# New step lists for the six queues of a four-layer graph network on eight cores

## The diff under test

Only the table `ORDER` differs. Every step is in the new lists once, as in the old; no step, tile, size or semaphore is changed. Nearly all lists move a little; what the text below speaks of are the loads, the first steps of each engine, and two other places. Cut to those:

```diff
 "SP":
-  load_bv3, load_folded 0, load_adjT 0, load_folded 1, load_adjT 1, load_Wv0T, load_xT 0, load_xT 1, load_WdownT,
-  load_adjT 2, load_adjT 3, load_xT 2, load_WoT, load_xT 3, load_rows, load_W2, load_x 0, load_WupT, load_x 1, ...
+  load_bv3, load_adjT 0, load_adjT 1, load_folded 0, load_folded 1, load_adjT 2, load_Wv0T, load_WdownT, load_xT 0,
+  load_xT 1, load_xT 2, load_xT 3, load_adjT 3, load_x 0, load_WoT, load_rows, load_W3, load_x 1, load_x 2, load_W2, ...
 "PE":
-  keep_busy 0, keep_busy 1, set_att, gram 0, set_vec, keep_busy 2, keep_busy 3, gram_turn 0, gram 1, att_v 0,
-  gram_turn 1, set_down, gram 2, att_v 1, set_wo, att_t 0, att_t 1, gram 3, att_scores 0, gram_turn 2,
-  att_scores 1, gram_turn 3, att_v 2, att_v 3, att_out_high 0, att_out_high 1, att_out 0, att_out 1, ...
+  keep_busy 0, keep_busy 1, keep_busy 2, gram 0, keep_busy 3, set_att, set_vec, gram_turn 0, gram 1, gram 2,
+  set_down, gram_turn 1, att_v 0, att_v 1, att_t 0, att_t 1, set_wo, att_scores 0, gram_turn 2, gram 3,
+  att_scores 1, att_v 2, gram_turn 3, att_out_high 0, att_out_high 1, att_out 0, att_v 3, att_out 1, ...
-  ... last_ctx0, last_ctx1, last_wo_high0, ...        (last_add1 before mha_wo_high 2)
+  ... last_ctx0, last_add1, last_ctx1, last_wo_high0, ...
 "DVE":
-  set_key_bias, set_rep, set_bias, set_reps, incidence 0, incidence 1, degrees 0, set_column, rest_att,
-  gram_scale 0, set_vec, rest_Wv0T, degrees 1, gram_scale 1, incidence 2, incidence 3, set_down, set_wo, ...
+  set_bias, set_reps, set_rep, incidence 0, incidence 1, degrees 0, gram_scale 0, incidence 2, rest_att,
+  set_vec, set_column, rest_Wv0T, degrees 1, gram_scale 1, set_down, incidence 3, degrees 2, gram_scale 2, ...
 "ACT":
-  high_att, x_high 0, high_Wv0T, x_high 1, gram_turn 0, adj_high 0, gram_turn 1, att_v 0, ...
-  ... gram_turn 3, adj_high 1, high_W1, e0_high 0, e0_high 1, ...
+  adj_high 0, high_att, high_Wv0T, adj_high 1, gram_turn 0, x_high 0, x_high 1, x_high 2, gram_turn 1, att_v 0, ...
+  ... e0_high 0, e0_high 1, high_W1, gram_turn 3, high_W2, high_W3, ...
 "POOL":
-  x_rest 0, x_rest 1, x_rest 2, x_rest 3, v0_rest 0, v0_rest 1, x_bias 0, e0_rest 0, ...   (adj_rest 0 later)
-  ... hyper_down 3, mha_div10 0, y2_rest 3, x1_bias 3, ...
+  adj_rest 0, adj_rest 1, x_rest 0, x_rest 1, v0_rest 0, x_rest 2, v0_rest 1, x_rest 3, x_bias 0, e0_rest 0, ...
+  ... hyper_down 3, x1_bias 3, y2_rest 3, mha_div01 0, ...
```

More of the change, by code:

```diff
@@ L73 @@
 ORDER = {
[L74 to L79, removed]
[6 rows of a table removed]
[L86 to L94, removed]
[9 rows of a table removed]
@@ L104 @@
[L104 to L107, removed]
[11 rows of a table removed]
-        ("hyper_down", 1), ("hyper_down", 2), ("hyper_y", 1), ("rest_WoT", 0), ("hyper_x", 3), ("hyper_y", 2),
[18 rows of a table removed]
@@ L138 @@
-    "ACT": [("high_att", 0), ("x_high", 0), ("high_Wv0T", 0), ("x_high", 1), ("gram_turn", 0), ("adj_high", 0),
-        ("gram_turn", 1), ("att_v", 0), ("v0_high", 0), ("x_high", 2), ("att_v", 1), ("v0_high", 1), ("x_high", 3),
-        ("att_t", 0), ("att_t", 1), ("att_exp", 0), ("gram_turn", 2), ("att_exp", 1), ("gram_turn", 3),
-        ("adj_high", 1), ("high_W1", 0), ("e0_high", 0), ("e0_high", 1), ("adj_high", 2), ("att_v", 2), ("att_v", 3),
-        ("v0_high", 2), ("high_W2", 0), ("high_W3", 0), ("att_t", 2), ("att_t", 3), ("att_exp", 2), ("att_exp", 3),
[8 rows of a table removed]
-        ("squares0", 2), ("squares1", 2), ("mha_xt", 0), ("gm_high", 3), ("mha_q", 0), ("y2_high", 1), ("hyper_x", 3),
[9 rows of a table removed]
@@ L161 @@
-    "POOL": [("x_rest", 0), ("x_rest", 1), ("x_rest", 2), ("x_rest", 3), ("v0_rest", 0), ("v0_rest", 1),
[4 rows of a table removed]
-        ("adj_rest", 3), ("x1_stats", 1), ("x1_stats", 2), ("hyper_down", 0), ("gm_rest", 0), ("gm_rest", 1),
[7 rows of a table removed]
+    "PE": [("keep_busy", 0), ("keep_busy", 1), ("keep_busy", 2), ("gram", 0), ("keep_busy", 3), ("set_att", 0),
+        ("set_vec", 0), ("gram_turn", 0), ("gram", 1), ("gram", 2), ("set_down", 0), ("gram_turn", 1), ("att_v", 0),
+        ("att_v", 1), ("att_t", 0), ("att_t", 1), ("set_wo", 0), ("att_scores", 0), ("gram_turn", 2), ("gram", 3),
+        ("att_scores", 1), ("att_v", 2), ("gram_turn", 3), ("att_out_high", 0), ("att_out_high", 1), ("att_out", 0),
+        ("att_v", 3), ("att_out", 1), ("att_t", 2), ("att_t", 3), ("att_scores", 2), ("att_scores", 3), ("gcn_ax", 0),
[9 rows of a table added]
+        ("hyper_out_high", 0), ("hyper_up_high", 2), ("hyper_up01", 2), ("hyper_out", 0), ("hyper_up23", 2),
+        ("hyper_down_high", 1), ("hyper_down", 1), ("hyper_down_high", 2), ("hyper_x", 3), ("mha_xt", 0),
+        ("hyper_down", 2), ("hyper_square", 1), ("hyper_square", 2), ("mha_qk_high", 0), ("mha_qk01", 0),
+        ("mha_qk23", 0), ("mha_v", 0), ("hyper_out_high", 1), ("hyper_out", 1), ("hyper_up_high", 3),
+        ("hyper_up01", 3), ("hyper_up23", 3), ("mha_scores0", 0), ("mha_xt", 1), ("hyper_out_high", 2),
+        ("hyper_out", 2), ("hyper_down_high", 3), ("mha_scores1", 0), ("mha_qk_high", 1), ("mha_qk01", 1),
+        ("mha_qk23", 1), ("hyper_down", 3), ("hyper_square", 3), ("mha_v", 1), ("mha_xt", 2), ("mha_turn00", 0),
+        ("mha_scores0", 1), ("mha_qk_high", 2), ("mha_qk01", 2), ("hyper_out_high", 3), ("hyper_out", 3),
[5 rows of a table added]
+        ("mha_wo_high", 1), ("mha_wo", 1), ("mha_ctx", 2), ("mha_turn00", 3), ("mha_wo_high", 2), ("mha_turn01", 3),
+        ("mha_wo", 2), ("mha_turn10", 3), ("mha_turn11", 3), ("last_ctx0", 3), ("last_add1", 3), ("last_ctx1", 3),
+        ("last_wo_high0", 3), ("last_wo0", 3), ("last_wo_high1", 3), ("last_wo1", 3)],
@@ new lines @@
+    "DVE": [("set_bias", 0), ("set_reps", 0), ("set_rep", 0), ("incidence", 0), ("incidence", 1), ("degrees", 0),
+        ("gram_scale", 0), ("incidence", 2), ("rest_att", 0), ("set_vec", 0), ("set_column", 0), ("rest_Wv0T", 0),
+        ("degrees", 1), ("gram_scale", 1), ("set_down", 0), ("incidence", 3), ("degrees", 2), ("gram_scale", 2),
+        ("set_wo", 0), ("degrees", 3), ("gram_scale", 3), ("att_exp", 0), ("att_exp", 1), ("rest_W1", 0),
[10 rows of a table added]
+        ("x1_norm", 3), ("x2_norm", 0), ("square_sum", 1), ("square_sum", 2), ("mha_xt", 0), ("hyper_down", 1),
+        ("hyper_down", 2), ("hyper_y", 1), ("hyper_y", 2), ("hyper_x", 3), ("hyper_out", 1), ("x2_means", 1),
[18 rows of a table added]
@@ new lines @@
+    "ACT": [("adj_high", 0), ("high_att", 0), ("high_Wv0T", 0), ("adj_high", 1), ("gram_turn", 0), ("x_high", 0),
+        ("x_high", 1), ("x_high", 2), ("gram_turn", 1), ("att_v", 0), ("v0_high", 0), ("att_v", 1), ("x_high", 3),
+        ("v0_high", 1), ("att_t", 0), ("att_t", 1), ("gram_turn", 2), ("att_exp", 0), ("att_exp", 1), ("e0_high", 0),
+        ("e0_high", 1), ("high_W1", 0), ("gram_turn", 3), ("high_W2", 0), ("high_W3", 0), ("att_v", 2),
+        ("adj_high", 2), ("adj_high", 3), ("att_v", 3), ("v0_high", 2), ("att_t", 2), ("att_t", 3), ("v0_high", 3),
+        ("att_exp", 2), ("att_exp", 3), ("e0_high", 2), ("gcn_ax", 0), ("gcn_ax", 1), ("e0_high", 3), ("gcn_1", 0),
[7 rows of a table added]
+        ("squares1", 2), ("mha_xt", 0), ("hyper_x", 3), ("gm_high", 2), ("gm_high", 3), ("mha_q", 0), ("y2_high", 1),
[3 rows of a table added]
+        ("mha_exp11", 0), ("mha_exp00", 1), ("mha_q", 2), ("mha_exp01", 1), ("mha_k", 2), ("mha_v", 2), ("mha_xt", 3),
[5 rows of a table added]
@@ L174 @@
+    "POOL": [("adj_rest", 0), ("adj_rest", 1), ("x_rest", 0), ("x_rest", 1), ("v0_rest", 0), ("x_rest", 2),
+        ("v0_rest", 1), ("x_rest", 3), ("x_bias", 0), ("e0_rest", 0), ("e0_rest", 1), ("x_bias", 1), ("x_bias", 2),
[11 rows of a table added]
         ("mha_div10", 3), ("x3_stats0", 1), ("x3_stats1", 1), ("x3_stats0", 2), ("x3_stats1", 2), ("x3_stats0", 3),
         ("x3_stats1", 3)],
-    "SP": [("load_bv3", 0), ("load_folded", 0), ("load_adjT", 0), ("load_folded", 1), ("load_adjT", 1),
-        ("load_Wv0T", 0), ("load_xT", 0), ("load_xT", 1), ("load_WdownT", 0), ("load_adjT", 2), ("load_adjT", 3),
-        ("load_xT", 2), ("load_WoT", 0), ("load_xT", 3), ("load_rows", 0), ("load_W2", 0), ("load_x", 0),
-        ("load_WupT", 0), ("load_x", 1), ("load_x", 2), ("load_Wqk3T", 0), ("load_W3", 0), ("load_x", 3),
+    "SP": [("load_bv3", 0), ("load_adjT", 0), ("load_adjT", 1), ("load_folded", 0), ("load_folded", 1),
+        ("load_adjT", 2), ("load_Wv0T", 0), ("load_WdownT", 0), ("load_xT", 0), ("load_xT", 1), ("load_xT", 2),
+        ("load_xT", 3), ("load_adjT", 3), ("load_x", 0), ("load_WoT", 0), ("load_rows", 0), ("load_W3", 0),
+        ("load_x", 1), ("load_x", 2), ("load_W2", 0), ("load_x", 3), ("load_Wqk3T", 0), ("load_WupT", 0),
```

## What the kernel has to compute

```python
# layer 0: attention weighted by the adjacency matrix
query, keyt, value = x @ Wq.T + bq, x @ Wk.T + bk, x @ Wv.T + bv
weight = adj * exp(einsum('bqd,bkd->bqk', query, keyt))
x = layernorm(x + (weight / weight.sum(2, keepdims=True)) @ value)
# layer 1: three graph convolutions, relu after the first two
h = relu(adj @ (x @ W1) + b1)
h = relu(adj @ (h @ W2) + b2)
x = layernorm(x + adj @ (h @ W3) + b3)
# layer 2: two hypergraph convolutions, H = (adj != 0)
h = layernorm2(relu(Dn * (H @ (Be * (H.T-like sum of x @ Wup.T))) + bup))   # gamma, beta
x = layernorm(x + hypergraph(h, Wdown) + bdown + x)
# layer 3: 8 heads, scores * 2*adj, softmax, output projection
attn = softmax(q @ k.T * HEAD_DIM**-0.5 * (adj + adj))
x = layernorm(x + (attn @ v) @ Wo.T + bo)
```

## Baseline

| | us |
|---|---|
| time, median of 2 runs | 151.23 (151.0 to 151.46) |
| profiled execution: its time | 150.5 |
| profiled execution: span of the slowest core | 148.7 |
| span of the other cores | 147.4 to 148.0 |
| TensorE busy | 139.9 (94%), granted clock 0.996 |
| DVE / ACT / POOL busy | 127.9 (86%) / 112.0 (75%) / 89.0 (60%) |

### Profiler output for the unedited kernel

One profiled execution on the slowest core, in us unless ns is written; L12 is line 12 of the kernel. 1 busy time (PEld: TensorE's weight loads), 2 busy tenths in 40 slices (PEclk: granted clock), 3 DMA queues, 4 the chain that ended last, 5 costly groups with the idle time before them and its releaser, 6 DMA issues.

```text
span 148.7 us, 3293 instructions; the slowest of 8 cores (147.4 to 148.7 us)
## 1 busy us (share of the span) xinstructions
PE 139.9 (94%) x1183; PEld 129.6 (87%) x1183; DVE 127.9 (86%) x341; ACT 112.0 (75%) x329; POOL 89.0 (60%) x97
## 2 busy tenths in 40 slices
PE   5997999999999999999999999899999999989970
PEld 4795999999999999999999999689889789757850
DVE  6779998499897796699979899798989999999994
ACT  3025576978759987795989259799999999999530
POOL 2007249694997015794998159894589379352541
PEclk9999999999999999999999999999999999999998
DMA  2999999100000000110001000000000000200123
GB/s 30 265 267 319 253 326 338 48 0 7 0 0 4 15 20 0 37 42 0 0 0 40 0 0 0 0 7 0 0 4 0 0 4 0 73 2 4 35 71 106
DMA packets 5184, 8.61 MB, mean 58 GB/s; under 512 B 688, under 2 KB 2992, under 8 KB 5168
## 3 DMA queue, kind: packets, MB, share of 16 engines
q1 hardware_dynamic: 5168, 8.41, 18.6%
HBM read 7.36 MB, written 1.05 MB: 57 GB/s over the span
## 4 chain that ended last, share of the span: by engine, by line
PE 71%; DVE 14%; DMA 5%; POOL 2%; issue 2%; ACT 2%; SPq 2%; DVEq 0%
PE ps L421 62%; DMA xT<-in_xT 5%; PE ps L735 3%; DVE pr L1181 2%; PE ps L766 2%; DVE mx L1187 2%; PE ps L676 1%; DVE x L1129 1%; DVE st L1120 1%; DVE Wv0T_rest L1060 1%; DVE var L1124 1%; POOL f_rest L1286 1%; DVE x L1172 1%; PE ps L761 1%; POOL x L1290 1%
## 5 line engine op out<-in xcount | busy, mean ns | idle before, releaser
L948 ACT ACTIVATE pr<-pr,mx 128x128 f32<-128x128 f32 x64 | 25.0, 405 | 0.2 <-DVE mx L1187 0.2
L1290 POOL TENSOR_TENSOR x<-x,rows 128x512 f32<-128x512 f32 x16 | 20.6, 1290 | 3.8 <-PE ps L421 3.8
L1335 POOL TENSOR_TENSOR pr<-pr,den 128x512 f32<-128x512 f32 x14 | 14.4, 1041 | 11.0 <-DVE den L1192 11.0
L1280 POOL TENSOR_TENSOR xT_rest<-xT,xT_high 128x512 fp32r<-128x512 f32 x4 | 5.6, 1406 | 15.2 <-ACT xT_high L844 15.2
L1135 DVE TENSOR_TENSOR z_rest<-ps,z_high 128x512 fp32r<-128x512 f32 x16 | 10.8, 687 | 4.2 <-ACT ps L901 2.0
L1129 DVE TENSOR_SCALAR x<-x,st,rstd 128x256 f32<-128x256 f32 x24 | 11.7, 534 | 2.3 <-POOL rstd L1322 2.1
L1322 POOL TENSOR_TENSOR rstd<-var,neg_half 128x2 f32<-128x2 f32 x12 | 9.3, 771 | 7.2 <-DVE var L1124 6.6
L948 ACT ACTIVATION_READ_ACCUMULATOR pr<-pr,mx 128x1 f32 x64 | 13.0, 203 | 0.0
L1317 POOL TENSOR_TENSOR up_rest<-upT,up_high 128x512 fp32r<-128x512 f32 x8 | 10.5, 1322 | 2.7 <-ACT upT L915 2.6
L1181 DVE SCALAR_TENSOR_TENSOR pr<-ps,adjB 128x512 f32<-128x512 f32 x16 | 10.5, 679 | 0.3 <-PE ps L421 0.2
L1187 DVE TENSOR_REDUCE mx<-pr 128x4 f32<-128x512 f32 x16 | 10.4, 673 | 0.1
(11 more groups left out here) (215 smaller groups left out, 537.6 us busy)
## 6 DMA issues: line engine op xcount, KB each, us to landing
split<-in_weights SPq DMA_DIRECT2D x4, 512.0 KB, 12.6
xT<-in_xT SPq DMA_DIRECT2D x4, 256.0 KB, 7.9
x<-in_x SPq DMA_DIRECT2D x4, 256.0 KB, 12.9
out_x<-x SPq DMA_DIRECT2D x8, 128.0 KB, 1.7
split<-in_weights SPq DMA_DIRECT2D x1, 516.0 KB, 8.0
folded<-in_weights SPq DMA_DIRECT2D x2, 256.0 KB, 4.3
adjT<-in_adjT SPq DMA_DIRECT2D x4, 128.0 KB, 6.7
split<-in_weights SPq DMA_DIRECT2D x2, 256.0 KB, 9.9
```

The source lines that it names most:

```text
L948: act.activation(pr[s][:, b, k, :], pr[s][:, b, k, :], ACT.Exp, bias=mx[s][:, b, k:k + 1], accum_out=den[s][:, b, 0, k:k + 1]).then_inc(ex ...
L1290: pool.tensor_tensor(t[s][:], t[s][:], row.unsqueeze(1).broadcast_to([P, GB, D]), ALU.add).then_inc(done, 1)
L1335: pool.tensor_tensor(pr[s][:, b, heads], pr[s][:, b, heads], den[s][:, b, 1, heads].unsqueeze(2).broadcast_to([P, HB, P]), ALU.mult).then_ ...
```

## Forecast, written ahead of the run

The prediction took TensorE to bound the kernel from 30 to 130 us. Start gain 2.3 less 0.9 less 0.1, so 1.3 to 1.5 us, plus some tenths in the tail: 151.2 - 1.7 = 149.5 us, range 148.1 to 151.0.

## On the chip

Change in run time: +1.7%.

The changed kernel is slower: 153.24 us median (151.61 to 153.84) against 150.43 us for the kernel before, timed beside it. The ratio is 1.0167, with a 95% interval of 1.0129 to 1.0205 (the quotient of the two medians alone is 1.019). So it is slower beyond the noise, but whether by more than 2% is not settled. The forecast of 149.5 us had the wrong sign. It counted from 151.23 us, the median of two runs; with eight runs more of the same kernel that median is 150.43 us.

The account below looks back on a forecast made before the run.

Parts of the forecast that it names:

- TensorE bounds the kernel from 30 to 130 us: TensorE idles 0.75 us of 100 there, always at full clock, so reordering the same work gains next to nothing.
- some tenths more: In the tail: last_add1, moved into the gap between the last two context products, gains some tenths of a us.
- Work worth 2.3 us moves ahead of the first real chain product: At the start: set_down (1.7 us), gram 2 (0.36) and gram_turn 1 (about 0.2) leave the bound stretch, 2.3 us.
- the reference value of 13.48 us: Profiled start of the first real chain product before the change; the forecast moved it to near 13.6 us.
- The 0.9 us for the rest passes: At the start: xT 0 loads 2.2 us later, and xT_rest holds its third pass until about 15.0 us, costing 0.9 us.
- TensorE's later work slides forward from there: After the start: later work moves earlier by the 1.3 to 1.5 us gained, though part may not reach the end.
- The clock: From 30 to 130 us TensorE was taken to run always at full clock.
- The strongest way to end slower: W1 and W2 land behind 1.0 MB more, TensorE stands several us: 154 us if 3 us beyond the gain.

## Review

### Why the prediction was wrong

The main cause of the slowdown: in the new order VectorE reaches the incidence step of the last stream (`incidence 3`) at about 19 us, just behind the start of a 1.3 us subtraction on GpSimd, and two of its small SBUF-to-SBUF instructions are held until a GpSimd instruction ends: 1.39 and 1.26 us in place of 0.29 and 0.16. All that VectorE does next for TensorE (scaling the product of stream 2, `gram_scale 2`, and finishing a bias row, `set_wo`) comes late, TensorE stands 1.2 and 1.1 us near 24 us, and on four of eight cores its clock then falls from 2.4 to 1.2 GHz for a little over 3 us. With two waits added to GpSimd, which only keep it out of VectorE's way, the same lists took 150.36 us in place of 153.24, against 150.1 us for the kernel before.

Point by point:

- **TensorE bounds the kernel from 30 to 130 us, so a new order can gain next to nothing there.** This held in the main: nothing was gained there. With the first 28 us in the old order and everything later in the new, the kernel took 150.63 us, ratio 1.0035; with the two halves exchanged, 154.38 us, ratio 1.0292. The whole change took 153.24 us, so the new later lists cost 0.5 us behind the old start and took back 1 to 2 us behind the new one. The "some tenths more" that the forecast put on the tail were not seen by themselves.
- **Work worth 2.3 us moves ahead of the first real chain product, which starts only 0.1 us later, and the rest passes cost 0.9 us, so 1.3 to 1.5 us are gained by 25 us.** This step failed, and for two reasons. First, that product started at 15.55 us on the slowest core, not near 13.6, and at 14.45 us on the earliest. The load of `xT 0` did not set this (only one core waited for it, 0.17 us, until 12.93), nor did the operands: on the slowest core the rest of `Wv0T` was ready at 14.01 us. TensorE was late in its own list. `gram 0` stood ahead of `set_att` and waited for VectorE until 7.58 us, and with a filler step behind it `set_att` began at 8.82 us in place of 5.52; TensorE then had `set_down` from 13.61 us on and `gram_turn 1` at 15.38, and took the chain product right behind them. Second, the reference value of 13.48 us was that of the profiled core alone, which was late: its `xT 0` was cast from 10.82 us on, against 8.75 to 9.72 on the others, and its subtraction for `Wv0T_rest` took 1.42 us beside a GpSimd subtraction, where the changed kernel shows 0.70 us. The other seven cores started the product at 12.07 to 12.74 us. By the middle of the eight cores the product started 2.6 us later than before (14.84 against 12.23 us), and this ate the 2.3 us. The 0.9 us for the rest passes was not paid: the third pass began 0.56 us behind the first, against 0.59 before. When TensorE reached the first scores product of stream 0, the new order was ahead by 0 us (middle of the cores: 21.52 us, against 21.96 with the 0.44 us of `gram 3` already done) to 0.3 us (slowest cores) of equal work, not by 1.4.
- **TensorE's later work slides forward from there.** This is the step that turned the sign: it slid back. Between that product and the scores product of stream 1 TensorE lost 2.3 us in two waits for VectorE. The prediction took every VectorE duration from where the old order had put it, and so put the effect of GpSimd on VectorE at nothing; in the new place three instructions of 0.29, 0.16 and 0.28 us took 1.39, 1.26 and 1.23 us.
- **The clock.** The prediction noted full clock from 30 to 130 us, where TensorE hardly idles, and had no term for what idle time would do to it before that. In the changed kernel TensorE had been idle 2.25 us of four, and four of eight cores went on at 0.50 of the clock. Filling the idle stretches with products of a constant tile, with nothing real starting earlier, took the kernel from 153.24 to 151.79 us, and no core of that profile had a mean clock below 0.992. The Trainium skill, "TensorE: Matmul & The Clock Gate", Part 1, says that a monitor halves the array's clock when TensorE has been too little at work; the traces agree in the direction, while two cores with 2.25 and 2.26 us idle between 22 and 26 us, the first of which fell to half clock and the second not, show that the amount of idle time alone does not decide it.
- **The strongest way to end slower** was named as late W1 and W2 holding up the exponentials near 26 us. The direction was the measured one and the mechanism was not: TensorE's list of waits on the slowest core has none on these weights or on any load.

Measured, the 2.8 us of slowdown (153.24 less 150.43) are lateness and clock in similar parts. With the idle stretches filled the kernel took 151.79 us, with the two waits on GpSimd 150.36 us: by these medians the clock is worth 1.4 us and the lateness 1.4 us. By the ratios to the kernel before (1.0167, 1.0115, 1.0032) it is 0.8 and 1.2 us.

What stays open: the later lists by themselves, and why they cost something behind the old start and gain behind the new one; which steps do this was not tried. Nor was it tried what each of the two added waits is worth alone. Two traces say that a held `set_wo` costs little: on a core of the kernel with the new start and the old rest, where it took 1.27 us and the two instructions of `incidence 3` their usual time, TensorE had no idle time from 20 to 28 us; and in the kernel before it took 1.24 us on core 0, TensorE waited 0.36 us, and that core ended at 147.8 us among the others. What decides which of the late cores lose their clock is open too.

### What to carry to other kernels

A duration in a trace belongs to its place: before moving a short SBUF-to-SBUF instruction of VectorE, look at what GpSimd does at the new place, since it can be held for a whole GpSimd instruction, and a schedule drawn with fixed durations does not see it. Where two engines collide like this, a wait that holds the one with slack out of the way can pay: here two waits took 2.0 to 2.9 us off the new order, though they only brought it back to the time of the old one. Take the start time of a step from several cores, not from the profiled one alone, and price an idle stretch of TensorE with the half clock that may follow it.

### What was not expected of the hardware

- A VectorE copy of 128x2 elements took 1.26 us in place of 0.16, and a `tensor_scalar` of 128x256 1.39 us in place of 0.29, each until a GpSimd instruction had ended. The time held lies inside the recorded length of the instruction, not in the idle time before it. When GpSimd had its instructions back to back, VectorE got one of its own through between two of them, so two short instructions took as long as two of GpSimd's (1.33 and 1.34 us).
- Who comes first is decided by tenths of a microsecond and differs between the cores of one execution: GpSimd 0.09 us ahead cost 2.2 us on VectorE in two instructions, GpSimd 0.22 us behind cost nothing in them, and the two cores ended 4.2 us apart (152.5 and 148.3 us), the fall of the clock on the first included.
- Equal idle time did not give an equal clock. Of eight cores with the same two waits, four went to half clock between 24 and 30 us and four did not. Core 6, idle 2.25 us of the four before 26 us, fell; core 7, idle 2.26 us, did not.
